# Small TensorE products spread between large ones, buffers and copies reordered, in the first layer of a two-layer graph attention kernel on eight cores

**Trace summary.** The page is one execution under the profiler, slowest core; times in us unless marked ns, Lnnn a source line. Parts: engine busy times, 40 slices in busy tenths (PEclk is TensorE's granted clock), DMA queues, the critical chain, the costliest instruction groups (busy, mean ns, idle before and its releaser), DMA issues.

```text
span 682.1 us, 9556 instructions; the slowest of 8 cores (670.6 to 682.1 us)
## 1 busy us (share of the span) xinstructions
PE 617.1 (90%) x3574; PEld 208.3 (31%) x3574; DVE 577.6 (85%) x861; ACT 423.0 (62%) x894; POOL 22.5 (3%) x19
## 2 busy tenths in 40 slices
PE   4799939987999799889998999999999999799994
PEld 3724204211422142233332223323233323222222
DVE  6397945687479568889997999999997899999986
ACT  3698895375456736383574896596665666355623
POOL 0000000000000000000000000000000005500001
PEclk9887978888899789979999999999999999999998
DMA  8969999999967803300000110000000000000000
GB/s 250 342 223 290 344 342 331 322 313 299 300 226 258 320 0 114 134 0 1 1 0 1 44 82 1 1 1 0 2 1 1 1 2 0 1 0 1 1 1 12
DMA packets 11621, 77.84 MB, mean 114 GB/s; under 512 B 2121, under 2 KB 2153, under 8 KB 2866
## 3 DMA queue, kind: packets, MB, share of 16 engines
q1 hardware_dynamic: 11570, 77.18, 34.0%
HBM read 76.88 MB, written 0.29 MB: 113 GB/s over the span
## 4 chain that ended last, share of the span: by engine, by line
PE 63%; DVE 20%; ACT 7%; issue 6%; DMA 3%; ACTq 0%; DVEq 0%; SPq 0%
PE ps L1413 32%; PE ps L1420 16%; DVE T L826 10%; PE ps L1241 4%; PE ps L1251 3%; ACT pos L385 3%; DVE T L957 2%; DMA raw<-in_adj 2%; PE ps L1452 2%; ACT bt L471 2%; PE ps L1292 2%; DVE T0s L957 1%; PE ps L1293 1%; DMA xs<-in_x 1%; PE ps L1149 1%
## 5 line engine op out<-in xcount | busy, mean ns | idle before, releaser
L957 DVE SCALAR_TENSOR_TENSOR T<-R,th,M 128x512 f32<-128x512 f32 x336 | 233.9, 762 | 3.4 <-PE ps L1420 3.4
L826 DVE SCALAR_TENSOR_TENSOR T<-r,th,pos 128x1024 f32<-128x1024 f32 x128 | 159.4, 1278 | 54.9 <-PE ps L1251 41.4
L385 ACT ACTIVATE pos<-raw 128x2048 bf16<-128x2048 int32 x64 | 119.6, 1904 | 78.9 <-DVE T L826 73.3
L1413 PE MATMUL ps<-T,Ws 128*64 128x512 f32 x672 | 152.9, 599 | 1.4 <-DVE T L957 1.3
L614 ACT ACTIVATE Ws<-h,bt 128x64 f32<-128x64 f32 x512 | 129.3, 335 | 20.8 <-PE ps L1420 10.6
L1241 PE MATMUL ps<-T,wh 128*64 128x512 f32 x512 | 129.4, 638 | 5.8 <-DVE T L826 5.6
L957 DVE SCALAR_TENSOR_TENSOR T0s<-R,th,M 128x512 f32<-128x512 f32 x176 | 119.6, 741 | 4.2 <-PE ps L1420 2.0
L1251 PE MATMUL ps<-T,d0e 128*32 128x512 f32 x512 | 73.6, 679 | 22.9 <-ACT A0s L503 22.3
L1420 PE MATMUL ps<-T,bt 128*32 128x512 f32 x672 | 81.8, 608 | 5.0 <-DVE T L957 5.0
L1413 PE MATMUL ps<-T0s,Ws 128*64 128x512 f32 x352 | 81.1, 600 | 5.4 <-DVE T0s L957 3.0
L1413 PEld LDWEIGHTS ps<-T,Ws 128*64 128x64 f32 x672 | 46.0, 137 | 102.8 <-issue 99.6
(11 more groups left out here) (221 smaller groups left out, 331.1 us busy)
## 6 DMA issues: line engine op xcount, KB each, us to landing
raw<-in_adj SPq DMA_DIRECT2D x64, 1024.0 KB, 9.9
R<-row_scores SPq DMA_DIRECT2D x3, 2048.0 KB, 7.2
r<-layer_row_scores SPq DMA_DIRECT2D x3, 512.0 KB, 12.4
xs<-in_x SPq DMA_DIRECT2D x1, 1024.0 KB, 6.2
qkv<-in_qkv SPq DMA_DIRECT2D x1, 390.0 KB
av<-in_a SPq DMA_DIRECT2D x1, 256.0 KB
row_scores<-sT SPq DMA_DIRECT2D x1, 144.0 KB
pw<-in_Pw SPq DMA_DIRECT2D x1, 128.0 KB
```

Of the source, the lines that this page charges most:

```text
L385: nc.scalar.activation(pos[:, u // 2 % PN, :, u % 2 * CH:(u % 2 + 1) * CH], raw[:, u % RS, :, :], ACT.Relu)\
L826: nc.vector.scalar_tensor_tensor(out=T0[:, num % TS, :], in0=r0[:, p % 2, :], scalar=th0[:, jt:jt + 1], in1=pos[:, (p * NG1 + jt // UJ) % ...
L957: p = nc.vector.scalar_tensor_tensor(out=T[u][:, h, :], in0=R[g % 2][:, h, :], scalar=th[:, jt, S * H + h:S * H + h + 1], in1=M[:, u, :], ...
L1413: last = nc.tensor.matmul(ps[p0:p0 + F, 3 * Q + hh // 2, :], Ws[:, u, h, :], T[u][:, h, :], start=(jt == j0), stop=(jt == j1 - 1))
```

**Timings so far.**

| | before |
|---|---|
| time, median of 3 | 680.1 us |
| the profiled execution: time / span of the slowest core (core 1) | 684.05 us / 682.1 us |
| spans of the eight cores | 670.6 to 682.1 us |
| granted TensorE clock, core 1 / the others | 0.944 / 0.954 to 0.963 |
| PE, DVE, ACT busy, core 1 | 617.1, 577.6, 423.0 us |
| layer 0's T tiles (VectorE), core 1 | 128 of 1278 ns |
| mean TensorE clock, 80 to 300 us, core 1 | 0.76 to 1.00 in slices of 20 us |
| mean TensorE clock, 340 to 600 us, core 1 | 1.00 |

**Task.**

```python
def layer0(h, adj, W, a):                       # graph attention, one head
    Wh = h @ W
    e = (Wh @ a_src)[:, None] + (Wh @ a_dst)[None, :]
    e = where(e > 0, e, 0.2 * e)
    attention = softmax(where(adj > 0, e, NEG_BIG), axis=1)
    return elu(attention @ Wh)

def layer1(h, edges, Qw, Qb, Kw, Kb, Vw, Vb, a, Pw, Pb):   # 8 heads, 8 classes
    Q, K, V = h @ Qw + Qb, h @ Kw + Kb, h @ Vw + Vb
    ...                                         # S1, S2: scores by class k and head
    e = S1[rows, clip(edges, 0, 7)] + S2[cols, clip(edges, 0, 7)]
    attn = softmax(where(edges >= 0, leaky_relu(e), 0), axis=1)
    return einsum('ijh,jhd->ihd', attn, V) @ Pw + Pb

h = maximum(layernorm(x), 0);  x = x + layer0(h, adj, ...)
h = maximum(layernorm(x), 0);  x = x + layer1(h, adj, ...)
```

**Change tried.**

- `rows_s` (16 small products) writes banks 0 and 1 and comes ahead of the transpose for the maximum.
- The cast of load 1 moves from ScalarE to VectorE; `cast_wait` stands where its count was waited for.
- `RS` 8 to 7, `TS` 6 to 8.
- `sums_out` comes one cast earlier, at (p, 0) of the second half; the fourth `squares` goes from (1, 0) to (1, 1); other ScalarE steps move by up to three groups.
- `sums_T` is cut into four pieces of two blocks, one in the middle of `products0` and one after it, for jq 2 and 3; the last pair's is cut in two halves in layer 1. `h_sums` is cut into eight pieces.
- `pair_hT` comes at the end of a pass, `doubled`, the flag's transpose and others at other tiles; VectorE's steps (finish, ELU, layer norm) move up to four tiles.
- TensorE waits for the constants before its first product (`WARM` is 0, so that loop is empty).

```diff
-    RS, PN, TS = 8, 3, 6
+    RS, PN, TS = 7, 3, 8
@@
+        def cast_wait(eng, u):
+            if u == 1:
+                eng.wait_ge(cast_v, 1)
+            else:
+                eng.wait_ge(cast_done, u + 1 if u == 0 else u)
@@ sync
                 if u >= RS:
-                    sp.wait_ge(cast_done, u - RS + 1)
-                    if u - RS < 2 * NG1 and u % 2 == 0:
+                    cast_wait(sp, u - RS)
+                    if u - RS < 2 * NG1 and (u - RS) % 2 == 0:
                         sp.wait_ge(code_v, (u - RS) // 2 + 1)
@@ scalar
             cast(0)
-            cast(1)
@@
-            SQUARES_AT = {(0, 3): 0, (0, 5): 1, (0, 7): 2, (1, 0): 3}
+            SQUARES_AT = {(0, 3): 0, (0, 5): 1, (0, 7): 2, (1, 1): 3}
@@
                 if half == 0:
...
-                    if p == 0 and g == 4:
+                    if p == 0 and g == 7:
                         doubled()
-                    if p > 0 and g == 1:
-                        sums_out(p - 1)
...
+                    if p > 0 and g == 5:
+                        pair_elu(p - 1)
+                    if p > 0 and g == 6:
+                        pair_square(p - 1)
...
                 else:
+                    if p > 0 and g == 0:
+                        sums_out(p - 1)
+                    if p > 1 and g == 1:
+                        pair_hT(p - 2)
...
-                    if p > 0 and g == 4:
-                        pair_elu(p - 1)
-                    if p > 0 and g == 5:
-                        pair_square(p - 1)
@@ vector
             values0(0, TG)
+            dve.wait_ge(raw_ld[1], 16)
+            nc.vector.tensor_scalar(pos[:, 0, :, CH:2 * CH], raw[:, 1, :, :], 0.0, None, ALU.max).then_inc(cast_v, 1)
@@
-            FINISH_AT = {14: (0, 1), 15: (2, 3), 16: (4,), 17: (5,)}
-            ELU_AT = {17: 0, 20: 1}
-            LN_AT = {21: (0,), 22: (1,), 24: (2,), 25: (3, 4), 26: (5, 6), 27: (7, 8), 28: (9, 10), 29: (11, 12),
-                     30: (13, 14), 31: (15,)}
+            FINISH_AT = {16: (0, 1), 17: (2, 3), 18: (4,), 19: (5,)}
+            ELU_AT = {19: 0, 22: 1}
+            LN_AT = {22: (0,), 23: (1,), 26: (2,), 27: (3, 4, 5), 28: (6, 7, 8), 29: (9, 10, 11), 30: (12, 13, 14), 31: (15,)}
@@ tensor
+            pe.wait_ge(consts, CONSTS)
+            for _ in range(WARM):
+                nc.tensor.matmul(ps[:, 7, :], identF[:, :], Wb[:, :, :].rearrange("p h c -> p (h c)"), start=True, stop=True)
             h_transposed(0)
@@
+            rows_s()
             pe.wait_ge(dmax_in, 1)
             nc.tensor.transpose(ps[0:1, 5, 0:P], dm[:, 0:1], identF[:, :]).then_inc(dmax_tr, 1)
-            rows_s()
@@ products0
                 if jq % 2 == 0:
                     values()
+                    between()
                     weights().then_inc(t0_used, 1)
                 else:
                     weights()
+                    between()
                     values().then_inc(t0_used, 1)
@@
-                    products0(p, jq)
+                    def small(part):
+                        if p == 0 and 4 <= jq < 8:
+                            h_sums(4 * (jq - 4) + 2 * part, 4 * (jq - 4) + 2 * part + 2)
+                        if p > 0 and jq in (2, 3):
+                            b = 4 * (jq - 2) + 2 * part
+                            sums_T(p - 1, b, b + 2)
+                    products0(p, jq, lambda: small(0))
+                    small(1)
...
-                    if p > 1 and jq == 0:
-                        pair_hT(p - 2)
-                    if p > 0 and jq == 3:
-                        sums_T(p - 1)
+                    if p > 0 and jq == NJ - 1:
+                        pair_hT(p - 1)
@@ layer 1
                     if jt == 0:
-                        sums_T(NP - 1)
+                        sums_T(NP - 1, IB, IB2)
@@
+                        if g == 0 and jt == 0:
+                            sums_T(NP - 1, 0, IB)
```

More of the change, by code:

```diff
@@ L65, in graph_attention_share @@
     ACT_WH = 5
+    WARM = 0
     out_v = out.rearrange("(b p) f -> p b f", p=P)
@@ L200, in graph_attention_share @@
         dmax_in, dmax_tr, dmax_top, dmax_ps = sem("dmax_in"), sem("dmax_tr"), sem("dmax_top"), sem("dmax_ps")
-        zeroed, code_v = sem("zeroed"), sem("code_v")
+        zeroed, code_v, cast_v = sem("zeroed"), sem("code_v"), sem("cast_v")
         dshift, dexp, sel_made, w0e_v, w0e_s = (sem("dshift"), sem("dexp"), sem("sel_made"), sem("w0e_v"),
@@ L318, in load_rows @@
                     .then_inc(r_ld[g % 2], 16)
-            sp.wait_ge(cast_done, NU1)
+            cast_wait(sp, NU1 - 1)
             load_rows(0, 0)
@@ L393, in rows_r @@
                     for t in range(2):
-                        nc.scalar.activation(r[:, t * CH:(t + 1) * CH], ps[:, 6 + t, :], ACT.Relu, bias=dm[:, 1:2])\
+                        nc.scalar.activation(r[:, t * CH:(t + 1) * CH], ps[:, t, :], ACT.Relu, bias=dm[:, 1:2])\
                             .then_inc(rrow_z, 1)
@@ L543, in _ @@
                         h_positive()
-                    if p == 0 and g == 4:
-                        doubled()
                     if p == 0 and g == 6:
                         h_means()
-                    if p > 0 and g == 1:
-                        sums_out(p - 1)
-                    if p > 1 and g == 2:
-                        pair_hT(p - 2)
[L552 to L555, removed]
+                    if p == 0 and g == 7:
+                        doubled()
+                    if p == 2 and g == 5:
+                        t_out(1)
+                    if p > 0 and g == 5:
+                        pair_elu(p - 1)
+                    if p > 0 and g == 6:
+                        pair_square(p - 1)
                     if p < NP - 1 and g == 6:
@@ L558, in _ @@
                 else:
+                    if p > 0 and g == 0:
+                        sums_out(p - 1)
+                    if p > 1 and g == 1:
+                        pair_hT(p - 2)
+                    if p > 1 and g == 3:
+                        t_out(2 * (p - 2))
+                    if p == 3 and g == 4:
+                        t_out(3)
                     if (p, g) in SQUARES_AT:
                         squares(SQUARES_AT[p, g])
-                    if p > 0 and g == 4:
-                        pair_elu(p - 1)
-                    if p > 0 and g == 5:
-                        pair_square(p - 1)
                     if p == 2 and g == 7:
@@ L567, in _ @@
                 cast(u)
-            t_out(2 * (NP - 3) + 1)
+            pair_elu(NP - 2)
             pair_square(NP - 2)
@@ L659, in wrap_up @@
                         tables((slice(JE, NT), slice(0, n * H)), (slice(0, JE), slice(H, n * H)))
-                act.wait_ge(cast_done, NU1)
+                cast_wait(act, NU1 - 1)
                 mask(0, 0)
@@ L818, in probs0 @@
                 if jt % UJ == 0:
-                    dve.wait_ge(cast_done, 2 * (p * NG1 + jt // UJ + 1))
+                    for half in range(2):
+                        cast_wait(dve, 2 * (p * NG1 + jt // UJ) + half)
                     if jt == 0:
@@ L886, in _ @@
                         classes(jt // UJ).then_inc(code_v, 1)
-                    if p == 1 and jt == 5:
+                    if p == 1 and jt == 6:
                         dve.wait_ge(mean_ps, 1)
@@ L893, in _ @@
                             .then_inc(mean_sb, 1)
-                    if p == 0 and jt == 24:
+                    if p == 0 and jt == 31:
                         dve.wait_ge(ld_pb, 16)
@@ L906, in _ @@
                             pair_ln(p - 1, n)
-                    if p == NP - 1 and jt == 23:
+                    if p == NP - 1 and jt == 21:
                         dve.wait_ge(t_sb, EARLY)
@@ L911, in _ @@
                             .then_inc(bmE_in, 1)
-                    if p == NP - 1 and jt == 28:
+                    if p == NP - 1 and jt == 27:
                         dve.wait_ge(bmE_tr, 1)
                         link.mark(nc.vector.tensor_reduce(bm8E[:, :], ps[0:H, 5, 0:P], AX.X, ALU.max))
-                    if p == NP - 1 and jt == 29:
+                    if p == NP - 1 and jt == 28:
                         link.after_all()
@@ L921, in _ @@
                             .then_inc(flag_in, 1)
-                    if p == 2 and jt == 10:
+                    if p == 2 and jt == 28:
                         dve.wait_ge(flag_tr, 1)
-                        link.mark(nc.vector.tensor_reduce(flagcol[:, 0:1], ps[0:1, 7, 0:P], AX.X, ALU.max))
-                    if p == 2 and jt == 11:
+                        link.mark(nc.vector.tensor_reduce(flagcol[:, 0:1], ps[0:1, 5, 0:P], AX.X, ALU.max))
+                    if p == 2 and jt == 29:
                         link.after_all()
@@ L928, in _ @@
                             .then_inc(flag_sum, 1)
-                    if p == 2 and jt == 12:
+                    if p == 2 and jt == 30:
                         dve.wait_ge(flag_sum, 1)
@@ L1154, in rows_s @@
             def rows_s():
```

(54 more changed lines are left out.)

**Effect.** Change in run time: -3.9%.

The changed kernel takes 654.85 us (median of four runs) where the kernel before took 680.0 us in the same session. The ratio is 0.9613, 95% interval 0.9548 to 0.9677: 26 us less (680 x 0.0387).

What follows compares the result with a forecast made beforehand. The prediction saw TensorE in layer 0 losing time mostly in waits at pass borders, then through its granted clock. Terms 4 + 3.6 + 6 + 2 + 2.5 - 3 = 15 us gave 665 us, between 655 and 677.

Steps and rivals of the forecast that it cites:

- The T slots: Layer 0: VectorE's 41.4 us of waiting for TensorE was read as room; going from six to eight slots had no term.
- a crowded second half of each pass: Second half of each pass: VectorE, carrying finish, ELU and layer norm more tightly, starves TensorE now and then; 2 us lost.
- The earlier copy: Pass borders: TensorE waits less for ScalarE's copy of the denominators; 4 us at the first, 3.6 us at the two others.
- The clock behind the small products: Three passes of layer 0: cutting the unbroken block into four pieces avoids the lower clock behind it; 8 us expected, 6 counted.
- The start of layer 1: Start of layer 1: cutting the same block of small products there gives 2 us.
- The start of the kernel: Kernel start: the 16 row products leave the path from the maximum to the first T tile; 2.5 us gained.
- The costs: Pass 0 and later: one raw buffer less costs about 1 us, part of 3 us counted against the change.
- The rival that the seven raw buffers would starve the casts: Pass 0: held buffers starve casts, ScalarE falls behind, borders come later at low clock; 686 us; slower was given 0.08.

**Why the prediction was too small.**

The main cause is that VectorE was allowed to run two T tiles further ahead, together with the copy of the denominators one cast earlier on ScalarE. In the kernel before, these two alone (with seven raw buffers for eight) took the time from 680.1 to 660.3 us, 19.4 of the 26 us by the ratio. Both let TensorE wait less, and products run at the higher clock more of the time: over passes 1 to 3, in the median core, its idle time fell from 18.3 to 7.45 us with the two parts and to 5.05 with the whole change, and its busy time, for the same 897 products, from 163.4 to 158.55 and 151.3 us. Point by point:

- **The T slots (nothing in the sum; 5.9 to 16 us measured).** This is the step that failed. The prediction read VectorE's 41.4 us of waiting for TensorE as room, and counted 2 us *against* the change for a crowded second half of each pass; six slots becoming eight had no term of their own. Those waits and the crowd are two halves of one thing. In the first half of a pass VectorE stood at a full ring. In the second, where finish, ELU and layer norm come between the tiles, it was the slow one, and TensorE waited for its tiles and ran at a lower clock behind some of the waits. The kernel before in pass 1, core 1, first VectorE, then TensorE:

```profile
105.81 2.48 DVE L826 SCALAR_TENSOR_TENSOR T<-r,th,pos 128x1024 f32<-128x1024 f32 x2 [12.86 <-PE ps L1251]
...
124.48 1.29 DVE L826 SCALAR_TENSOR_TENSOR T<-r,th,pos 128x1024 f32<-128x1024 f32 x1 [7.26 <-PE ps L1251]
```

```profile
139.93 2.46 PE L1241 MATMUL ps<-T,wh 128*64 128x512 f32 x8 [1.92 <-DVE T L826]
142.32 3.03 PE L1251 MATMUL ps<-T,d0e 128*32 128x512 f32 x16
145.29 1.94 PE L1241 MATMUL ps<-T,wh 128*64 128x512 f32 x8
148.02 1.94 PE L1241 MATMUL ps<-T,wh 128*64 128x512 f32 x8 [0.79 <-DVE T L826]
```

A deeper ring moves work from the second half into the first. Eight slots alone in the kernel before gave 5.9 us (passes 11.4 us shorter, 2 us lost ahead of them, and 7.3 us in the span of the median core); on top of the early copy they gave 9.3 us by the ratios. The changed kernel with six slots took 671.1 us for 654.9, 16 us more. I read the larger number as the later places of the other steps, which lean on the lead (not tried apart): with six slots TensorE waits 2.27 and 2.65 us in pass 3 for a copy and a step tied to T tiles.
- **The earlier copy (7.6 us forecast: 4 at the first border, 3.6 at the two others).** The mechanism was right and the size small. Alone in the kernel before it gave 10.1 us; the first border came 5.5 us earlier, and the passes behind were 7.5 us shorter together in the median core, more than the cast itself, 1.8 us at each border. Undone in the changed kernel it cost 7.8 us.
- **The clock behind the small products (6 us forecast).** The drop is real: in the kernel before, on the slowest core, what stood behind the three unbroken blocks took 6.9 us longer than at the higher clock (eight products 3.54 to 3.68 us for 1.94, and the next 16 2.66 and 3.01 us for 1.92 in two of the passes). But not all of it came back with the pieces, for in the changed kernel with the blocks of passes 1 to 3 put back the clock falls at only 11 of 24 (eight cores, three passes), in the kernel before at 17 of 24. Put back, they cost 2.5 us in the passes and 4.6 us by the ratios, no more than the measurement allows by chance; the span of the median core grew by 0.4 us. Most of what the clock gave back came without the pieces: of 12.1 us of busy time in the median core, slots and copy alone gave 4.8, VectorE's old places put back took 3.85, and the blocks put back 2.5.
- **The start of layer 1 (2 us forecast, nothing measured).** From its first product to the end it takes 391.8 us before and 392.1 after in the median core, and 390.5 with slots and copy alone, where the block there is whole. On the slowest core the pieces here run wholly at the lower clock, with 3.64 us for the 16 products between them.
- **The start of the kernel (2.5 us forecast).** The first T tile came 3.4 us earlier on the slowest core and 1.2 us in the median one, but the kernel could not keep it. In pass 0 ScalarE's casts wait for the adjacency, before and after, and the cast ahead of the second squares starts at 74.33 us instead of 74.82 on the slowest cores:

```profile
74.82 1.91 ACT L385 ACTIVATE pos<-raw 128x2048 bf16<-128x2048 int32 x1 [1.29 <-DMA raw<-in_adj]
```

```profile
74.33 1.91 ACT L393 ACTIVATE pos<-raw 128x2048 bf16<-128x2048 int32 x1 [0.92 <-DMA raw<-in_adj]
```

- **The costs (1 us forecast for the raw buffer).** With seven buffers and eight slots alone the first border came 2.0 us later, and with the early copy in both kernels 3.6 us later (98.4 us for 94.8). The rest of the change gives back 0.9 us of it (97.5). A wait that the forecast did not have stands just ahead of that border: the doubled weights are copied out three groups later on ScalarE, and VectorE waits for them at tile 31 of pass 0, and the next tiles of T with it. That is 9.7 us of VectorE's time and 6.2 us of TensorE's, waits of the changed kernel from 60 to 330 us:

```profile
DVE pb L909 <- ACT cb L502: 9.7, 1, 9.7
PE ps L1254 <- DVE T L838: 6.2, 1, 6.2
```

What it costs in the end was not tried by itself: TensorE's wait for the copy behind it is 3.3 us in the changed kernel and 8.8 us with slots and copy alone, so most of the one wait may only stand in place of the other.

The rival that the seven raw buffers would starve the casts and end at 686 us did not come about: adjacency loads took 15.7 us to land for 9.9 before, but passes 1 and 2 took their 53 us each while the loads ran at 332 and 333 GB/s.

What stays open: 5.5 us by the medians, 6.9 us by the ratios, lie between the kernel with slots and copy alone (660.3 us) and the changed one (654.9 us). In the passes of the median core it is 9.6 us, and VectorE's new places (7.0 us longer when undone) and the pieces (2.5 us) account for it. But in the time of the slowest core the new places, undone, moved nothing (0.6 us by the ratio), and the pieces no more than chance allows; where the rest comes from was not taken apart. Whether slots and copy help each other is not shown: the times hint at it by 0.5%, within the intervals, and the spans of the median core say the opposite (13.1 us by the copy and 7.3 by the slots alone, 17.8 together).

**What to carry to other kernels.**

Where two engines share a ring, and one has its extra work in one half of a period while the other has it in the other, the long waits of one are not spare room: each waits in turn, and the depth of the ring sets how much is evened out. Count a deeper ring as a term of its own, made of the waits for tiles of the engine that sets the end and of the low clock behind them; here it was 5.9 us alone. A copy that frees an accumulator for the next stage goes ahead of every task on its engine that could be done later (10.1 us here). An earlier start bought nothing here that could be seen ahead of a stage that waits for transfers.

**What the runs showed of the hardware.**

- TensorE's clock can fall at small products with no idle time in the trace ahead of it: after 32 products onto 64 and 1 columns in an unbroken row, the next eight took 3.31 us for 1.94. It happened at 17 of 24 such blocks in the kernel before and at 11 of 24 in the changed kernel with the blocks put back; with each block cut into four pieces between large products, the eight behind the last piece took 1.94 us in all 24 cases. Why it happens at some blocks and not at others stays open. Behind 6.25 and 3.34 us of idle time, with eight products between them, 16 products took 3.44 us for 1.92. The Trainium skill (TensorE: Matmul & The Clock Gate, part 1) ties the lower level, 1.2 GHz, to idle time. By that rule, the trace agrees behind the waits; the blocks are a case without any.
- The cores of one execution differ in their clock and, with it, in their span. In the changed kernel's profiled execution two cores had spans of 653.4 and 652.8 us at a mean clock of 0.972, the six others 644.8 to 647.7 us at 0.980 to 0.985. Much of it is at the start of layer 1: from its first product to the group of 32 these two took 21.3 and 21.5 us (256.60 to 277.85 and 256.15 to 277.68), core 2 only 15.3 us (252.93 to 268.22). The time is that of the unluckiest core, here some 7 us above the median one, so a change is better read from the eight traces together with the time than from the time alone.
